# Expert router: entmax 1.5 by bisection, or in closed form from pairwise margins

**Profile.** One profiled execution on the slowest core, in us unless ns is written; L12 is line 12 of the kernel. 1 busy time (PEld: TensorE's weight loads), 2 busy tenths in 40 slices (PEclk: granted clock), 3 DMA queues, 4 the chain that ended last, 5 costly groups with the idle time before them and its releaser, 6 DMA issues. The chain is left out here.

```text
span 2733.6 us, 35592 instructions
## 1 busy us (share of the span) xinstructions
PE 2524.4 (92%) x11574; PEld 2061.5 (75%) x11574; DVE 1916.4 (70%) x3422; ACT 1332.4 (49%) x2288; POOL 1284.5 (47%) x1162
## 2 busy tenths in 40 slices
PE   7999999999999999936889889999999999999997
PEld 5788778887888788825667667878778787788886
DVE  2677777778777777748878887565875658755445
ACT  3455555565555555523345444444444444444443
POOL 2244554445444544423254445444655546555454
PEclk8999999999999999978999999999999999999998
DMA  4110020001100010024445444443344434344441
GB/s 154 59 31 31 31 70 31 31 31 33 64 27 29 10 37 31 23 78 160 145 162 173 160 152 155 167 166 135 144 158 163 160 145 152 143 160 154 164 163 67
DMA packets 99965, 283.56 MB, mean 104 GB/s; under 512 B 6384, under 2 KB 76416, under 8 KB 83456
## 3 DMA queue, kind: packets, MB, share of 16 engines
q1 hardware_dynamic: 99712, 282.01, 30.0%
q10 hardware_dynamic: 128, 0.03, 0.0%
HBM read 212.42 MB, written 69.60 MB: 103 GB/s over the span
## 5 line engine op out<-in xcount | busy, mean ns | idle before, releaser
L1314 POOL TENSOR_TENSOR hid_lo<-full,hid_hi 128x512 fp32r<-128x512 f32 x384 | 497.3, 1307 | 749.0 <-ACT full L1414 507.7
L1711 PE MATMUL m_ps<-m_t_hi,m_w 128*128 128x512 f32 x896 | 365.1, 407 | 84.1 <-DVE full L1589 59.3
L1711 PE MATMUL m_ps<-hid_hi,m_w 128*128 128x512 f32 x1024 | 407.2, 398 | 7.0 <-DVE gated L1607 6.7
L1713 PE MATMUL m_ps<-hid_hi,m_w 128*128 128x512 f32 x1024 | 404.0, 395 | 0.0
L1712 PE MATMUL m_ps<-hid_lo,m_w 128*128 128x512 f32 x1024 | 403.7, 394 | 0.0
L1589 DVE SCALAR_TENSOR_TENSOR full<-m_ps,bias_cols,sum 128x512 f32<-128x512 f32 x384 | 287.9, 750 | 155.2 <-PE m_ps L1713 136.6
L1712 PE MATMUL m_ps<-m_t_lo,m_w 128*128 128x512 f32 x896 | 355.9, 397 | 0.0
L1713 PE MATMUL m_ps<-m_t_hi,m_w 128*128 128x512 f32 x896 | 355.8, 397 | 0.0
L1411 ACT ACTIVATE hid_hi<-m_ps,bias_cols 128x512 fp32r<-128x512 f32 x128 | 88.3, 690 | 474.1 <-PE m_ps L1713 474.1
L1418 ACT ACTIVATE hid_hi<-full 128x512 fp32r<-128x512 f32 x256 | 161.9, 632 | 290.9 <-DVE full L1589 290.8
L1711 PEld LDWEIGHTS m_ps<-m_t_hi,m_w 128*128 128x128 f32 x896 | 172.2, 192 | 151.2 <-DVE full L1589 75.4
(11 more groups left out here) (184 smaller groups left out, 5689.0 us busy)
## 6 DMA issues: line engine op xcount, KB each, us to landing
m_w<-prepared SPq DMA_DIRECT2D x96, 1408.0 KB, 6.0
prepared<-m_w SPq DMA_DIRECT2D x32, 1408.0 KB, 5.8
h_store<-h_out SPq DMA_DIRECT2D x32, 512.0 KB, 3.2
m_raw<-in_L_ffn_W SPq DMA_DIRECT2D x64, 256.0 KB, 6.4
gate_bc<-gate_rows SPq DMA_DIRECT2D x31, 512.0 KB, 6.9
h_in<-h_store SPq DMA_DIRECT2D x24, 512.0 KB, 4.4
h_in<-in_L_attn_x SPq DMA_DIRECT2D x8, 512.0 KB, 5.1
raw<-in_L_attn_Wf SPq DMA_DIRECT2D x8, 512.0 KB, 7.9
```

Source lines behind the costliest of these rows:

```text
L1314: nc.gpsimd.tensor_tensor(out=hid_lo[:, k, :], in0=full[:, k, :], in1=f32(hid_hi[:, k, :]), op=ALU.subtract).then_inc(hid_ready, 1)
L1711: nc.tensor.matmul(out, w[0], x[0], start=first, stop=False, skip_group_check=True)
L1713: return nc.tensor.matmul(out, w[1], x[0], start=False, stop=last, skip_group_check=True)
```

**Starting point.**

| what | us |
|---|---|
| timed, median of 3 (lowest to highest) | 2732.36 (2730.82 to 2738.14) |
| profiled execution | 2735.29, its span 2733.6 |
| TensorE matmul busy | 2524.4 (92%) |
| VectorE busy | 1916.4 (70%) |
| ScalarE, GpSimd busy | 1332.4 (49%), 1284.5 (47%) |
| share of the chain that ended last: TensorE, VectorE | 32%, 6% |
| bisection lines on that chain, as the page lists them | L1556 1%, L1554 1%, L1560 1%, L1561 0%, L1558 0% |

**Task.**

```python
def entmax_bisect(X, alpha=1.5, n_iter=25):
    d = X.shape[-1]                      # 8 experts
    Xs = X * (alpha - 1.0)
    max_val = jnp.max(Xs, axis=-1, keepdims=True)
    tau_lo = max_val - 1.0
    tau_hi = max_val - (1.0 / d) ** (alpha - 1.0)
    f_lo = jnp.sum(jnp.maximum(Xs - tau_lo, 0.0) ** 2, axis=-1, keepdims=True) - 1.0
    def body(i, carry):
        tau_lo, dm, _ = carry
        dm = dm * 0.5
        tau_m = tau_lo + dm
        f_m = jnp.sum(jnp.maximum(Xs - tau_m, 0.0) ** 2, axis=-1, keepdims=True) - 1.0
        tau_lo = jnp.where(f_m * f_lo >= 0.0, tau_m, tau_lo)
        return (tau_lo, dm, tau_m)
    _, _, tau_m = jax.lax.fori_loop(0, n_iter, body, (tau_lo, tau_hi - tau_lo, tau_lo))
    p = jnp.maximum(Xs - tau_m, 0.0) ** 2
    return p / jnp.sum(p, axis=-1, keepdims=True)

gates = entmax_bisect(xt @ Wr + br)
gates = jnp.where(gates > 1e-9, gates, 0.0)
h = jax.nn.relu(jnp.einsum('td,edf->etf', xt, W1) + b1[:, None, :])
y = jnp.einsum('etf,efd->etd', h, W2) + b2[:, None, :]
out = jnp.einsum('etd,te->td', y, gates)
```

**Patch.** The score is no longer halved. For each token all 64 differences of two scores are formed; an expert belongs to the support when the sum of squares of the positive ones against it is below 4. The size of the support, the sum and the sum of squares of its scores then give the threshold with one square root, which GpSimd computes as a power of -0.5. There are three steps: for pair 0 `compare` in w = -1, `support` in w = 0 and `close` in w = 1; for later pairs in blocks 18, 21 and 25 of the pair before. Transpose, keeping and store of the gates move from w = 6 and 7 to w = 1 and 2 for pair 0, and from blocks 0 and 1 of the pair to blocks 26 and 27 of the one before for the others. The first expert, which was evicted with its bias alone and multiplied by its gates on GpSimd later, is evicted with its gates like the others.

```diff
-        FIRST_STEPS = {-2: 5, -1: 3, 0: 3, 1: 3, 2: 3, 3: 2, 4: 2, 5: 4}
-        LATER_STEPS = {18: 3, 19: 1, 20: 1, 21: 3, 22: 3, 23: 1, 24: 1, 25: 3, 26: 3, 27: 1, 28: 1, 29: 3, 30: 1}
-        CLOSED = 6
+        def gate_step(w):
+            if w < FP:
+                return 0, {-1: "compare", 0: "support", 1: "close"}.get(w)
+            p, i = w // QPP + 1, w % QPP
+            return (p, {18: "compare", 21: "support", 25: "close"}.get(i)) if p < PAIRS else (p, None)
...
 # SyncE
-                    if w == CLOSED + 1:
+                    if w == 2:
                         store_gates(0)
-                        load_gate(0, 1)
                         load_gate(0, 0)
-                    if p and i == 1:
-                        store_gates(p)
-                    if i % FP == 1 and (p or i > CLOSED + 1):
+                    if i == 27 and p + 1 < PAIRS:
+                        store_gates(p + 1)
+                    if i % FP == 1 and w > 2:
                         load_gate(p, i // FP)
...
 # GpSimd
-            def add_first(j):
-                at = acc[0][:, j % 2, (j // 2) * S:(j // 2 + 1) * S]
-                pool.wait_ge(first_loaded, DMA)
-                pool.wait_ge(out_gated, j + 1)
-                nc.gpsimd.tensor_tensor(out=t_sum[:, j, :], in0=t_sum[:, j, :],
-                                        in1=gate_first[:, (j // 2) * S:(j // 2 + 1) * S], op=ALU.mult).then_inc(first_added, 1)
-                pool.wait_ge(first_added, 2 * j + 1)
-                nc.gpsimd.tensor_tensor(out=at, in0=at, in1=t_sum[:, j, :], op=ALU.add).then_inc(first_added, 1)
+            def root(p):
+                pool.wait_ge(disc_ready, p + 1)
+                nc.gpsimd.tensor_tensor(out=tau[:, 5, :], in0=tau[:, 4, :], in1=neg_half[:, 0:1].to_broadcast([P, NB]),
+                                        op=ALU.pow).then_inc(root_ready, 1)
...
-                if FP * 2 <= w < FP * 3:
-                    add_first(w % FP)
-                if w >= FP * 2:
+                if w == 1:
+                    root(0)
+                if w >= 0 and p + 1 < PAIRS and i == 24:
+                    root(p + 1)
+                if w >= FP:
                     add_expert(w // FP - 1, w % FP)
...
 # VectorE
-            def bisect(n):
-                half = SPAN * 0.5 ** n
-                landed(nc.vector.scalar_tensor_tensor(out=work[:, :, :], in0=score[:, :, :], scalar=half, in1=each(lo),
-                                                      op0=ALU.subtract, op1=ALU.subtract))
+            def compare_scores(p):
+                dve.wait_ge(spare_full, spare_fill(p, "logits") + 1)
+                nc.vector.tensor_tensor(out=score[:, :, :], in0=spare[:, 0:NB * E].rearrange("p (n e) -> p n e", e=E),
+                                        in1=br_bc[:, :].unsqueeze(1).to_broadcast([P, NB, E]), op=ALU.add).then_inc(spare_free, 1)
+                dve.wait_ge(spare_free, spare_fill(p, "logits") + 1)
+                landed(nc.vector.tensor_reduce(out=top, in_=score[:, :, :], op=ALU.max, axis=AX.X))
+                landed(nc.vector.tensor_tensor(out=score[:, :, :], in0=score[:, :, :], in1=each(top), op=ALU.subtract))
+                landed(nc.vector.tensor_tensor(out=margin[:, :, :, :], in0=score[:, :, :].unsqueeze(2).to_broadcast([P, NB, E, E]),
+                                               in1=score[:, :, :].unsqueeze(3).to_broadcast([P, NB, E, E]), op=ALU.subtract))
+                landed(nc.vector.scalar_tensor_tensor(out=margin[:, :, :, :], in0=margin[:, :, :, :], scalar=0.0,
+                                                      in1=margin[:, :, :, :], op0=ALU.max, op1=ALU.mult))
+
+            def find_support(p):
+                landed(nc.vector.tensor_reduce(out=work[:, :, :], in_=margin[:, :, :, :], op=ALU.add, axis=AX.X))
+                landed(nc.vector.tensor_scalar(work[:, :, :], work[:, :, :], LEVEL, None, ALU.is_lt))
+                landed(nc.vector.tensor_reduce(out=size, in_=work[:, :, :], op=ALU.add, axis=AX.X))
+                landed(nc.vector.reciprocal(size, size))
+                landed(nc.vector.tensor_tensor(out=work[:, :, :], in0=work[:, :, :], in1=score[:, :, :], op=ALU.mult))
+                landed(nc.vector.tensor_reduce(out=total, in_=work[:, :, :], op=ALU.add, axis=AX.X))
+                landed(nc.vector.tensor_tensor(out=work[:, :, :], in0=work[:, :, :], in1=score[:, :, :], op=ALU.mult))
+                landed(nc.vector.tensor_reduce(out=spread, in_=work[:, :, :], op=ALU.add, axis=AX.X))
+                landed(nc.vector.tensor_tensor(out=top, in0=total, in1=size, op=ALU.mult))
+                landed(nc.vector.tensor_tensor(out=total, in0=total, in1=top, op=ALU.mult))
+                landed(nc.vector.tensor_tensor(out=spread, in0=total, in1=spread, op=ALU.subtract))
+                nc.vector.scalar_tensor_tensor(out=disc, in0=spread, scalar=LEVEL, in1=size,
+                                               op0=ALU.add, op1=ALU.mult).then_inc(disc_ready, 1)
+
+            def close_gates(p):
+                dve.wait_ge(root_ready, p + 1)
+                landed(nc.vector.tensor_tensor(out=inverse, in0=inverse, in1=disc, op=ALU.mult))
+                landed(nc.vector.tensor_tensor(out=top, in0=top, in1=inverse, op=ALU.subtract))
+                landed(nc.vector.tensor_tensor(out=work[:, :, :], in0=score[:, :, :], in1=each(top), op=ALU.subtract))
                 landed(nc.vector.scalar_tensor_tensor(out=work[:, :, :], in0=work[:, :, :], scalar=0.0, in1=work[:, :, :],
                                                       op0=ALU.max, op1=ALU.mult))
                 landed(nc.vector.tensor_reduce(out=total, in_=work[:, :, :], op=ALU.add, axis=AX.X))
-                if n < NITER:
-                    landed(nc.vector.tensor_scalar(step, total, 1.0, half, ALU.is_ge, ALU.mult))
-                    landed(nc.vector.tensor_tensor(out=lo, in0=lo, in1=step, op=ALU.add))
-
-            def close_gates(p):
-                landed(nc.vector.reciprocal(step, total))
-                landed(nc.vector.tensor_tensor(out=work[:, :, :], in0=work[:, :, :], in1=each(step), op=ALU.mult))
+                landed(nc.vector.reciprocal(size, total))
+                landed(nc.vector.tensor_tensor(out=work[:, :, :], in0=work[:, :, :], in1=each(size), op=ALU.mult))
...
                 if n:
-                    if n > 1:
-                        dve.wait_ge(acc_added, added(n - 1, j))
-                    dve.wait_ge(gate_loaded[n % 2], (n + 1) // 2 * DMA)
-                    nc.vector.scalar_tensor_tensor(out=gated[:, j, :], in0=out_bank(j), scalar=b2_col(e, j % 2),
-                                                   in1=gate_bc[n % 2][:, (j // 2) * S:(j // 2 + 1) * S],
-                                                   op0=ALU.add, op1=ALU.mult).then_inc(out_gated, 1)
-                else:
-                    nc.vector.tensor_scalar(t_sum[:, j, :], out_bank(j), b2_col(e, j % 2), None, ALU.add).then_inc(out_gated, 1)
+                    dve.wait_ge(acc_added, added(n - 1, j))
+                dve.wait_ge(gate_loaded[n % 2], (n // 2 + 1) * DMA)
+                nc.vector.scalar_tensor_tensor(out=gated[:, j, :], in0=out_bank(j), scalar=b2_col(e, j % 2),
+                                               in1=gate_bc[n % 2][:, (j // 2) * S:(j // 2 + 1) * S],
+                                               op0=ALU.add, op1=ALU.mult).then_inc(out_gated, 1)
...
 # TensorE
-                    if w == CLOSED:
+                    if w == 1:
                         transpose_gates(0)
-                    if p and i == 0:
-                        transpose_gates(p)
+                    if p + 1 < PAIRS and i == 26:
+                        transpose_gates(p + 1)
```

More of the change, by code:

```diff
@@ L27 @@
 EPS = 1e-5
-NITER = 25
 THRESH = 1e-9
@@ L1114, in expert_mixture @@
         gate_bc = [sb(f"gate_bc{s}", [P, 2 * S]) for s in range(2)]
-        gate_first = sb("gate_first", [P, 2 * S])
         hid_hi, hid_lo = (sb(f"hid_{n}", [P, 4, S], F32R) for n in ("hi", "lo"))
@@ L1125, in expert_mixture @@
         work = sb("work", [P, NB, E])
-        tau = sb("tau", [P, 4, NB])
+        tau = sb("tau", [P, 6, NB])
+        margin = sb("margin", [P, NB, E, E])
         gates = sb("gates", [P, E, NB])
@@ L1148, in expert_mixture @@
         var_ready, rstd_ready, z_ready = sem("m_var"), sem("m_rstd_s"), sem("m_z_ready")
-        gates_ready, first_loaded, first_added = (sem(n) for n in ("gates_ready", "first_loaded", "first_added"))
+        gates_ready, disc_ready, root_ready = (sem(n) for n in ("gates_ready", "disc_ready", "root_ready"))
         dve_done = sem("m_dve_done")
@@ L1158, in added @@
         def added(n, j):
-            return 4 * (n - 1) + j + 1
+            return 4 * n + j + 1
         def x_moments(p, t):
@@ L1188, in summed @@
             return 6 * q - 1 + place if q else place - (place > 2)
-        FIRST_STEPS = {-2: 5, -1: 3, 0: 3, 1: 3, 2: 3, 3: 2, 4: 2, 5: 4}
```

(62 more changed lines are left out.)

**After the run.** The changed kernel takes 2665.41 us (median of 4 runs, 2662.8 to 2671.13) against 2731.89 us in the same session.

A forecast was written before the change was run, and what follows sets the result against it. VectorE was taken to bound the expert stage while the first pair is routed. Gains of 25 us (head), 7 (gate wait) and 11 (later pairs) sum to 43 us, giving 2689 us, 8 times in 10 between 2670 and 2707.

The forecast's parts named there:

- the mechanism for the head: First pair's expert stage: VectorE sets the pace, bisection is in its chain; blocks fall from 14.56 to about 11 us.
- The head's arithmetic: First pair's routing: 25 iterations, 30 us, removed; 5 us net added; 25 us gained.
- The gates: First pair's gates ready in block 1, needed in block 3; most of the 10.3 us row wait goes: 7 us.
- about 5 us a pair are to be had: Later pairs' iterations, blocks 18 to 30, TensorE 95.39% busy: part lost to three larger VectorE lumps, 11 us in all.
- The way to slower: First expert's gates outlast block 2 while weight transfers hold the head: 10 us wait, nothing saved, 2744 us; slower 0.02.
- 25 + 7 + 11: Gains in us forecast for the head, the first pair's wait for gate rows, and the later pairs; sum 43 us.

**Why the time fell by 66.5 us and not by the 43 that were forecast.**

**The main cause.** While the first pair is computed, VectorE also sums and splits the weights and is the engine that sets the pace, so most of the router's time on it was on the path, in the head of the stage and again in blocks 18 to 30, where the second pair is routed. Bisection put back for the first pair alone, with its old gate timing, costs 35 us of the 66.5 (2703.45 us); put back for the second pair alone it costs 22 us (2687.9 us, and blocks 18 to 31 take 174.33 us, as in the old kernel, against 154.50). With 22 long multiplications that nothing uses put into VectorE at the same places instead, the closed form staying, the kernel took 2691.22 us, 25 us more: it is VectorE's time that counts there. The remaining 10 us are in the section with the third and fourth pair; no run put the bisection back there.

**The direction and the mechanism for the head were right.** The forecast said that VectorE bounds the first blocks and that 25 iterations come off its chain. A block with three iterations took 14.5 us before; without router work it takes 10.9 us, as forecast. Blocks 1 and 2, which hold two of the closed form's steps and the wait for the gates, still take 14.1 and 16.7 us.

**The head's arithmetic was sized too small.** The forecast took 30 us out, put 5 us in and reckoned 25 us. Between two kernels that both keep the old gate timing, one with the closed form and one with the bisection for the first pair, the head differs by 29.4 us. The iterations had been priced at the 1.18 us of undisturbed ones. In the old trace the router's 130 operations in the head were busy 35.8 us, 9.5 us of it the extra time of ten operations that took about 1 us longer; the 25 new ones are busy 7.2 us. So 28.6 us of busy time went, close to the 29.4 us that the head gained.

**The gates.** Less waiting for gate rows was forecast to bring 7 us. With gates and first expert as before, the head takes 7.7 us more, while the whole kernel takes 2669.94 us, 5.5 us more by the ratio, with intervals that overlap. That the size came out right is luck, as two errors cancel. The wait fell from 10.3 to 1.2 us and GpSimd's doubled work in four blocks went away, which with the late gates make 13.2 us in blocks 8 to 12; but TensorE now waits 5.3 us for the gates in block 1 and runs 3.6 us at half clock after it, and block 3 starts 5.2 us later than with the late gates. The forecast did not see that new wait, nor GpSimd's part.

**The step that failed was "about 5 us a pair are to be had", 11 us in all for the three later pairs.** That price was too low for the second pair by a factor of about four. It was read from one window, 1900 to 2000 us, in which TensorE was busy 95.39 of 100. That window lies in the second pair's blocks, whose weights are loaded ready made, and where the third pair is routed; VectorE waited 8.4 us for TensorE in it. The second pair's own routing happens earlier, in the first pair's blocks 18 to 30, while weights are still being split. Before the change, in blocks 18 to 31, TensorE was busy 150.38 of 174.87 us, and VectorE never waited for it (the window, then VectorE's waits):

```profile
1503.14:1678.01 174.87, 150.38 (x614) 115.94 (x613) 146.34 (x264) 76.67 (x123) 77.79 (x59) 0.95 0.45 156
...
DVE sum L1576 <- ACT sum L1397: 21.6, 11, 2.5
DVE sum L1576 <- issue: 1.2, 3, 0.4
DVE full L1589 <- issue: 0.4, 1, 0.4
```

The wait for ScalarE's sum follows from VectorE's own work: before each of these eleven waits ScalarE had itself waited for VectorE's `full`, and `sum` is the fourth operation from there, behind a weight conversion (ScalarE and VectorE before the change):

```profile
1515.04 0.63 ACT L1418 ACTIVATE hid_hi<-full 128x512 fp32r<-128x512 f32 x1 [6.06 <-DVE full L1589]
...
1516.10 1.36 ACT L1368 ACTIVATE m_w<-m_raw 128x1408 fp32r<-128x1408 f32 x1
1517.37 0.58 ACT L1397 ACTIVATE sum<-m_ps 128x512 f32<-128x512 f32 x1
...
1518.04 0.69 DVE L1576 TENSOR_TENSOR sum<-m_ps,sum 128x512 f32<-128x512 f32 x1 [2.17 <-ACT sum L1397]
```

VectorE's waits after the change:

```profile
DVE sum L1589 <- ACT sum L1394: 17.4, 8, 2.2
DVE full L1602 <- PE m_ps L1708: 5.3, 5, 1.9
DVE sum L1589 <- PE m_ps L1708: 4.0, 2, 2.0
DVE sum L1593 <- PE m_ps L1708: 1.4, 1, 1.4
```

Waits of VectorE for TensorE went from nothing to 10.7 us: the bound begins to pass from one engine to the other in this section, where TensorE is now busy 143.71 of 154.50 us. VectorE's busy time in it fell by 24.4 us (146.34 to 121.95) and the section by 20.4. For the two pairs after that the forecast's rate was about right: block 31 to 127 gained 9.9 us. That figure is loose, because the changed kernel and the four experiments, all with the closed form in both pairs, took 1009.9 to 1019.0 us for this section and the old one 1025.2. The scatter is in TensorE's busy time (1001.9 to 1011.0 us in those five, 1009.1 before, with granted clocks of 0.98 to 1.00 by pair). Its idle time there is steady: 16.1 us before, 8.0 to 8.4 us in all five. So about 8 us are the change's, and the other 2 are scatter.

So 25 + 7 + 11 should have been about 29 + 8 + 20 + 10. These four make 67 us.

**The way to slower did not happen.** It had the first expert's gates arrive after block 2 with 10 us of wait, and weight transfers holding the head. (Its 2744 us is 1.6 us too high: 10 us on top of 2732.4 is 2742.4.) The gates arrived 1.2 us late, and from the start of the stage to block 18 VectorE waited for a weight transfer once, 0.6 us.

**What to carry to other kernels.**

An operation that is moved or removed is priced in the stretch where it runs, not in the stretch whose result it serves: work for pair 1 sat in pair 0's blocks, and the same 25 iterations were worth 20 us there against 10 us for the two later pairs together. A window with TensorE at 95% says nothing of an earlier one where it is at 86%. VectorE's share does not tell the two apart, as it was 83% and 84%. The direct test is the engine's own list of waits: an engine that waits for nobody in a stretch, or only for a link that follows from its own work, passes on most of what is taken from it or given to it (0.82 to 0.85 here, in blocks 18 to 31). When a result is made available earlier, look at the in-order engine that has to pick it up, since the 5.3 us wait moved there.

**What the runs showed of the hardware.**

VectorE operations with operands in SBUF are sometimes about 1 us longer, while GpSimd is at work. Of the router's 520 operations in the old trace 75 took over 0.6 us; each of the 75 began while a GpSimd operation ran and ended 0.02 to 0.14 us after it. Four lines of the old trace, minimum, median and maximum ns:

```profile
L1554 DVE SCALAR_TENSOR_TENSOR work<-score,tau x100: 211/224/1319, 1247.8 to 2375.7; 128x64 f32<-128x64 f32 x100
L1558 DVE TENSOR_REDUCE tau<-work x100: 219/220/223, 1249.3 to 2377.3; 128x8 f32<-128x64 f32 x100
L1560 DVE TENSOR_SCALAR tau<-tau x96: 171/171/1153, 1249.6 to 2370.8; 128x8 f32<-128x8 f32 x96
L1561 DVE TENSOR_TENSOR tau<-tau x96: 166/168/1210, 1249.8 to 2371.7; 128x8 f32<-128x8 f32 x96
```

An example of one, VectorE and GpSimd before the change:

```profile
1580.06 1.30 DVE L1554 SCALAR_TENSOR_TENSOR work<-score,tau 128x64 f32<-128x64 f32 x1
...
1579.87 1.42 POOL L1314 TENSOR_TENSOR hid_lo<-full,hid_hi 128x512 fp32r<-128x512 f32 x1 [0.66 <-ACT full L1419]
```

GpSimd's instruction ends at 1581.29 us and VectorE's, begun after it, at 1581.36. The reductions, with a single input, are never held up in 100 executions (223 ns at most), though nine of them began with over 1.1 us of a GpSimd operation still to run. The Trainium skill, page "SBUF — State Buffer", section "Who interferes with whom", states that a VectorE instruction with two SBUF inputs contends with a GpSimd instruction that reads SBUF, that some single-input forms, `tensor_scalar` among them, can contend as well, and that `tensor_reduce` never does on trn2. The trace agrees, with 1319, 1153 and 223 ns as the longest of each.

What had not been expected is that these delays weigh so much: 14.9 us of the router's 40.4 us between blocks 17 and 32 of pair 0, and 22.0 of 47.7 us in the next pair. Their number fell about in proportion to the operations: 15 of 127 became 3 of 25 in the first place, and 22 of 127 became 5 of 25 in the second.
